# Attention over pixels: the scores of the later key chunks in two products of 128 rows and one of 34, and a fourth of the low halves of P on GpSimd

### What is the reference?

```python
t = jnp.einsum('bchw,oc->bohw', x, Wt) + bt[None, :, None, None]
Q = t[:, :LATENT]; V = t[:, LATENT:2 * LATENT]; K = t[:, 2 * LATENT:]     # each (B, 96, 4096) once flattened
score = jnp.einsum('bcq,bck->bqk', Qf, Kf) / jnp.asarray(RDK, x.dtype)    # RDK = 96 ** 0.5
index = jax.nn.softmax(score, axis=1)                                     # over the queries
out = jnp.einsum('bcq,bqk->bck', Vf, index).reshape(B, LATENT, H, W)
out = jnp.einsum('bchw,oc->bohw', out, Wd) + bd[None, :, None, None]
return out + x
```

### Which lines change?

For the seven later chunks the 96 + 96 + 98 = 290 rows of a tile's three products are put into two products of 128 rows and one of 34. For this, copies of rows of q_hi and k_hi are put by DMA under the rows of q_lo, q_hi, k_hi and k_lo (32 rows under the one pair, 30 and the two maximum rows under the other), and the last 34 rows lie in `q_third` and `k_third` twice, at partitions 0 and 64. TensorE now goes by fours of tiles: the full products of the first two, the 34-row products of all four in turn from the low and the high half of the rows, and the full products of the other two after the sums of one earlier tile; the sums and maxima of the four follow. The score banks of the later chunks are four (`y_bank` is the fourth), so the transposes and projections move to the ring of two banks of the maxima, behind the maxima of the fourth, fifth and sixth four of a pass. GpSimd makes `p_lo` of every fourth tile (the last of each four), `p_hi` and `p_lo` are rings of six, the maxima of a pass end one four before its end, and the preparation of the later keys is moved. The diff, cut to its core:

```diff
     S_RING = 3
+    FOUR = 4
     LO_AHEAD = 2
     M_RING = 2
-    P_RING = 5
+    P_RING = 6
     LAG = 2
+    IN_SECOND = (0, P - L - 2)
+    IN_FIRST = (IN_SECOND[1], IN_SECOND[1] + P - L)
+    THIRD = (IN_FIRST[1], L)
+    THIRD_ROWS = THIRD[1] - THIRD[0]
...
-    QK = [(name[0], int(name[1:])) for name in "k0 q0 q1 q2 q3 q4 q5 q6 q7 k1 k2 k3 k4 k5 k6 k7".split()]
+    QK = [(name[0], int(name[1:])) for name in "k0 q0 q1 q2 q3 q4 q5 q6 q7 k1 k2 k5 k6 k7 k3 k4".split()]
...
-            (3, 6): ("k", 5), (3, 11): ("k", 6), (3, 16): ("k", 7)}
+            (2, 9): ("k", 5), (2, 11): ("k", 6), (2, 13): ("k", 7)}
     FACTOR_AT = (2, 7)
-    WD_AT = (2, 9)
-    RAW_HI_AT = {(0, 0): ("q", 5), (0, 2): ("q", 6), (0, 4): ("q", 7), (0, 6): ("k", 1), (2, 8): ("k", 2),
-                 (2, 12): ("k", 3), (3, 2): ("k", 4)}
+    WD_AT = (3, 9)
+    RAW_HI_AT = {(0, 0): ("q", 5), (0, 2): ("q", 6), (0, 4): ("q", 7), (0, 6): ("k", 1), (2, 7): ("k", 2),
+                 (3, 1): ("k", 3), (3, 5): ("k", 4)}
     RAW_COPY_AT = {(0, 7): ("q", 4), (1, 2): ("q", 5), (1, 4): ("q", 6), (1, 6): ("q", 7), (2, 3): ("k", 1),
-                   (2, 10): ("k", 2), (2, 14): ("k", 3), (3, 3): ("k", 4)}
+                   (2, 8): ("k", 2), (3, 2): ("k", 3), (3, 6): ("k", 4)}
...
-    for p in range(FIRST - 1, LAST_PASS - 1):
-        end = BASE[p + 1] - BASE[p]
-        for i in range(QT // 2):
-            at = (p, end - 2 * AHEAD + 2 * i) if i < AHEAD else (p + 1, 2 * (i - AHEAD))
-            MAX_AT[at[0]][at[1]] = [(p + 2, 2 * i), (p + 2, 2 * i + 1)]
-    JOIN_AT = [BASE[p + 1] - BASE[p] - 2 * AHEAD - 1 for p in range(LAST_PASS)]
+    end = BASE[FIRST] - BASE[FIRST - 1]
+    for i in range(AHEAD):
+        MAX_AT[FIRST - 1][end - 2 * AHEAD + 2 * i] = [(FIRST + 1, 2 * i), (FIRST + 1, 2 * i + 1)]
+    FOURS = QT // FOUR
+    def maxima_of_four(p, b):
+        of, n = (p + 1, FOUR * (b + 1)) if b < FOURS - 1 else (p + 2, 0)
+        return [(of, n + i) for i in range(FOUR)] if of <= LAST_PASS else []
+    TURN_FOUR = 3
+    PROJECT_FOURS = (4, 5)
+    M_USES = [("max", n) for n in range(MAX_BASE[FIRST + 1] + FOUR)]
+    for p in range(FIRST, LAST_PASS + 1):
+        for b in range(FOURS):
+            M_USES += [("max", MAX_BASE[of] + n) for of, n in maxima_of_four(p, b)]
+            if b == TURN_FOUR:
+                M_USES.append(("turn", p - FIRST))
+            if b in PROJECT_FOURS:
+                M_USES.append(("project", HALVES * (p - FIRST) + PROJECT_FOURS.index(b)))
+    M_USE_AT = {use: u for u, use in enumerate(M_USES)}
...
-    TURN_AT = [QT - 8] * LAST_PASS + [6]
-    PROJECT_AT = [[QT - 5, QT - 1]] * LAST_PASS + [[10, 13]]
+    POOL_LO += [g for g in range(BASE[FIRST], TILES - 1) if (g - BASE[FIRST]) % FOUR == FOUR - 1]
...
-        y_sb = sb("y_sb", [CH, HALVES, CHUNK])
+        y_sb = x_stage[0:CH, CHUNKS - 2, :, :]
+        q_third, k_third = (v_all[0:P // 2 + THIRD_ROWS, :].bitcast(F16)[:, half * N:(half + 1) * N] for half in range(2))
...
+        later_s_bank = [s_bank[(BASE[FIRST] - S_RING + i) % S_RING] for i in range(S_RING)] + [y_bank]
...
+        def s_of(g):
+            return s_bank[g % S_RING] if g < BASE[FIRST] else later_s_bank[(g - BASE[FIRST]) % FOUR]
+        def m_of(*use):
+            return m_bank[M_USE_AT[use] % M_RING]
+        def wait_m_free(eng, *use):
+            u = M_USE_AT[use]
+            kind, n = M_USES[u - M_RING] if u >= M_RING else (None, 0)
+            if kind == "max":
+                eng.wait_ge(max_taken, n + 1)
+            elif kind == "turn":
+                eng.wait_ge(att_lo_done, n + 1)
+            elif kind == "project":
+                eng.wait_ge(y_done, n + 1)
+        def wait_later_s_free(eng, g):
+            at = g - BASE[FIRST]
+            if at == FOUR - 1:
+                eng.wait_ge(tile_copied, QK.index(("k", 7)) - FROM_PSUM + 1)
+            else:
+                wait_s_free(eng, g - (FOUR if at >= FOUR else S_RING))
...
-                    row = k_hi[L + r:L + r + 1, pass_cols(p)].rearrange("o (p t) -> o p t", t=KT)
+                    rows = k_hi[L + r:L + r + 1, pass_cols(p)] if p < FIRST else k_lo[L + r:L + r + 1, cols(p - FIRST + 1)]
+                    row = rows.rearrange("o (p t) -> o p t", t=KT)
                     sp.dma_start(row, max_rows[:, r, :]).then_inc(max_row_in, 16)
+            def pack(hi, lo, third, hi_cols, at, landed):
+                sp.dma_start(hi[L:P, hi_cols] if hi is k_hi else lo[L:P, at],
+                             hi[IN_FIRST[0]:IN_FIRST[1], hi_cols]).then_inc(landed, 16)
+                sp.dma_start(lo[LS:P, at] if hi is k_hi else hi[LS:P, at],
+                             hi[IN_SECOND[0]:IN_SECOND[1], hi_cols]).then_inc(landed, 16)
+                for half in range(2):
+                    sp.dma_start(third[half * P // 2:half * P // 2 + THIRD_ROWS, at],
+                                 hi[THIRD[0]:THIRD[1], hi_cols]).then_inc(landed, 16)
+            def pack_q(half):
+                sp.wait_ge(tile_hi_done, QK.index(("q", (half + 1) * CHUNKS // 2 - 1)) + 1)
+                sp.wait_ge(v_turned, CHUNKS // 2)
+                at = slice(half * N // 2, (half + 1) * N // 2)
+                pack(q_hi, q_lo, q_third, at, at, q_packed)
+            def pack_k(c):
+                sp.wait_ge(tile_hi_done, QK.index(("k", c)) + 1)
+                sp.wait_ge(v_turned, CHUNKS)
+                pack(k_hi, k_lo, k_third, pass_cols(c + FIRST - 1), cols(c), k_packed[c])
...
             for p in range(1, FIRST):
                 move_max_rows(p)
+                pack_q(p - 1)
+            pack_k(1)
             for c in range(CHUNKS):
                 if c + 1 < CHUNKS:
                     move_max_rows(c + FIRST)
+                if c + 2 < CHUNKS:
+                    pack_k(c + 2)
...
-            pool.wait_ge(wd_scaled, 1)
-            pool.wait_ge(wd_hi_done, 1)
-            nc.gpsimd.tensor_tensor(wd_lo[:, :], wd_in[:, :], wd_hi[:, :], ALU.subtract).then_inc(wd_done, 1)
             copy_lo("k", 2)
-            copy_lo("k", 3)
             for c in range(CHUNKS - 1):
-                if c == 1:
-                    for i in range(4, CHUNKS):
-                        copy_lo("k", i)
+                lo_tiles = [g for g in POOL_LO if BASE[c + FIRST] <= g < BASE[c + FIRST + 1]]
+                for g in lo_tiles[0:1]:
+                    pool_lo(g)
                 for half in range(2):
                     pool.wait_ge(acc_out[half], c + FIRST)
                 nc.gpsimd.tensor_tensor(acc_sb[:, :, 0:L], acc_sb[:, :, 0:L], acc_sb[:, :, L + 1:V2], ALU.add)\
@@ -526,12 +605,35 @@
                         nc.gpsimd.tensor_tensor(acc_sb[:, :, 0:L + 1], acc_sb[:, :, 0:L + 1],
                                                 acc_first[:, p, :, 0:L + 1], ALU.add).then_inc(first_added, 1)
                         pool.wait_ge(first_added, p + 1)
+                    for g in lo_tiles[1:2]:
+                        pool_lo(g)
...
+                if c == 0:
+                    for n, i in enumerate((5, 6, 7, 3, 4)):
+                        for g in lo_tiles[2 + n:3 + n]:
+                            if n == 4:
+                                pool.wait_ge(max_rows_done, 2 * (c + FIRST) + 4)
+                            pool_lo(g)
+                        copy_lo("k", i)
+                        if n == 1:
+                            pool.wait_ge(wd_scaled, 1)
+                            pool.wait_ge(wd_hi_done, 1)
+                            nc.gpsimd.tensor_tensor(wd_lo[:, :], wd_in[:, :], wd_hi[:, :], ALU.subtract)\
+                                .then_inc(wd_done, 1)
+                    for g in lo_tiles[7:]:
+                        pool_lo(g)
+                else:
+                    for n, g in enumerate(lo_tiles[1:], 1):
+                        if n == FOURS - 2 and c + FIRST < LAST_PASS:
+                            pool.wait_ge(max_rows_done, 2 * (c + FIRST) + 4)
+                        pool_lo(g)
...
-                    pe.wait_ge(max_taken, number - M_RING + 1)
+                    wait_m_free(pe, "max", number)
                 k = k_hi[0:L, max_cols(p)].rearrange("l (p t) -> l t p", t=KT)
-                nc.tensor.matmul(m_bank[number % M_RING][:, :], k[:, kt, :], q_hi[0:L, cols(qb)],
+                nc.tensor.matmul(m_of("max", number)[:, :], k[:, kt, :], q_hi[0:L, cols(qb)],
...
+            def full_scores(g, dst, begin, end, start, stop):
+                p = PASS_OF[g]
+                c = p - FIRST + 1
+                t = g - BASE[p]
+                q = slice(t * P, (t + 1) * P)
+                nc.tensor.matmul(dst, q_lo[:, q], k_hi[:, pass_cols(p).start + begin:pass_cols(p).start + end],
+                                 start=start, stop=False)
+                last = nc.tensor.matmul(dst, q_hi[:, q], k_lo[:, c * CHUNK + begin:c * CHUNK + end], start=False,
+                                        stop=stop)
+                if stop:
```

(161 more changed lines are left out.)

14 lines of the change are left out of this document (5 added, 9 removed).

### What does the profiler show before the change?

The page is one execution under the profiler, slowest core; times in us unless marked ns, Lnnn a source line. Parts: engine busy times, 40 slices in busy tenths (PEclk is TensorE's granted clock), DMA queues, the critical chain, the costliest instruction groups (busy, mean ns, idle before and its releaser), DMA issues.

```text
span 426.1 us, 10638 instructions; the slowest of 8 cores (424.8 to 426.1 us)
## 1 busy us (share of the span) xinstructions
PE 412.3 (97%) x3368; PEld 272.8 (64%) x3368; DVE 365.5 (86%) x625; ACT 318.6 (75%) x619; POOL 64.4 (15%) x69
## 2 busy tenths in 40 slices
PE   7989899999999999999999999999999999999995
PEld 6654456566666666676666666666666666766664
DVE  3968889999878999999989998899889989966555
ACT  3767769879877777777778677768776777788893
POOL 5432647333310010001000010001000100000000
PEclk9999999999999999999999999999999999999999
DMA  7800100000000020002000110002000200020201
GB/s 166 266 10 19 39 3 2 0 2 3 2 2 0 22 57 2 2 3 74 2 2 3 37 38 2 3 21 55 2 2 2 75 2 1 2 53 25 75 3 37
DMA packets 9732, 11.87 MB, mean 28 GB/s; under 512 B 3646, under 2 KB 4752, under 8 KB 9680
## 3 DMA queue, kind: packets, MB, share of 16 engines
q1 hardware_dynamic: 9492, 11.01, 9.7%
q10 hardware_dynamic: 188, 0.19, 0.2%
HBM read 7.81 MB, written 3.15 MB: 26 GB/s over the span
## 4 chain that ended last, share of the span: by engine, by line
PE 85%; DVE 5%; issue 3%; DMA 3%; SPq 3%; ACT 1%; DVEq 0%; ACTq 0%
PE acc_bank L678 29%; PE s_bank L640 12%; PE s_bank L653 12%; PE s_bank L641 12%; PE m_bank L550 12%; DVE part_max L996 4%; DMA x_stage<-x_parts 3%; SPq L371 2%; PE y_bank L728 1%; PE y_bank L727 1%; PE y_bank L726 1%; PE y_bank L714 1%; DVE p_lo L1110 1%; PE y_bank L611 0%; PE acc_bank L571 0%
## 5 line engine op out<-in xcount | busy, mean ns | idle before, releaser
L895 ACT ACTIVATE p_hi<-s_bank 128x512 f16<-128x512 f32 x255 | 151.4, 594 | 83.6 <-PE s_bank L653 83.4
L1110 DVE TENSOR_TENSOR p_lo<-s_bank,p_hi 128x512 f16<-128x512 f32 x247 | 169.6, 686 | 37.4 <-ACT s_bank L903 36.0
L996 DVE TENSOR_REDUCE part_max<-m_bank 128x1 f32<-128x512 f32 x256 | 172.8, 682 | 6.2 <-PE m_bank L550 5.7
L903 ACT ACTIVATE s_bank<-s_bank 128x512 f32<-128x512 f32 x247 | 147.2, 596 | 0.0
L678 PE MATMUL acc_bank<-v_ops,p_hi 128*128 128x193 f16 x1024 | 146.9, 246 | 0.1
L678 PE MATMUL acc_bank<-v_ops,p_lo 128*128 128x97 f16 x1024 | 140.9, 207 | 0.2 <-DVE p_lo L1110 0.2
L678 PEld LDWEIGHTS acc_bank<-v_ops,p_hi 128*128 128x128 f16 x1024 | 100.0, 98 | 14.4 <-issue 1.1
L678 PEld LDWEIGHTS acc_bank<-v_ops,p_lo 128*128 128x128 f16 x1024 | 98.8, 97 | 16.1 <-issue 4.5
L550 PE MATMUL m_bank<-q_hi,k_hi 96*128 96x512 f16 x256 | 97.2, 380 | 4.6 <-DVE part_max L996 4.4
L653 PE MATMUL s_bank<-k_hi,q_hi 98*128 98x512 f16 x255 | 97.0, 380 | 0.0
L640 PE MATMUL s_bank<-k_lo,q_hi 96*128 96x512 f16 x255 | 96.7, 379 | 0.1
(11 more groups left out here) (167 smaller groups left out, 268.2 us busy)
## 6 DMA issues: line engine op xcount, KB each, us to landing
x_stage<-x_parts SPq DMA_DIRECT2D x16, 256.0 KB, 8.1
y_sb<-x SPq DMA_DIRECT2D x8, 384.0 KB, 3.5
y<-y_sb SPq DMA_DIRECT2D x14, 192.0 KB, 2.1
y<-y_sb SPq DMA_DIRECT2D x4, 96.0 KB, 1.8
k_hi<-max_rows SPq DMA_DIRECT2D x20, 1.0 KB, 2.0
k_hi<-k_hi SPq DMA_DIRECT2D x2, 96.0 KB, 2.1
w_in<-w_parts ACTq DMA_DIRECT2D x1, 144.0 KB, 3.0
w_in<-w_parts SPq DMA_DIRECT2D x1, 144.0 KB, 3.2
```

The lines of the kernel that those rows point to most:

```text
L895: nc.scalar.activation(p_hi[:, g % P_RING, :], s, ACT.Exp, bias=P_SHIFT, scale=exp_scale)
L903: nc.scalar.activation(full, s, ACT.Exp, bias=P_SHIFT, scale=exp_scale).then_inc(p_done, 1)
L996: nc.vector.tensor_reduce(part_max[:, kt, qb:qb + 1], m_bank[number % M_RING][:, :], axis=AX.X, op=ALU.max).then_inc(max_taken, 1)
L1110: nc.vector.tensor_tensor(p_lo[:, g % P_RING, :], s_bank[g % S_RING][:, :], p_hi[:, g % P_RING, :], ALU.subtract).then_inc(p_lo_done, 1)
```

### What were the times without the change?

| what | value |
|---|---|
| time, median of 3 runs | 427.15 us (427.09 to 427.33) |
| the profiled execution's own time | 427.67 us |
| span of its slowest core | 426.1 us (cores: 424.8 to 426.1) |
| granted TensorE clock, mean of the cores | 0.994 to 1.000 |
| PE busy | 412.3 us, 97%, 3368 matmuls |
| DVE busy | 365.5 us, 86% |
| ACT busy | 318.6 us, 75% |
| POOL busy | 64.4 us, 15% |
| low halves of P on DVE | x247, 686 ns each |
| low halves of P on POOL (first pass only) | x8, 1154 ns each |
| maxima on DVE | x256, 682 ns each |

### What was predicted before the run?

TensorE was taken to set the time in the later chunks, ScalarE in the last pass. The sum was 427.2 - 22 (fours) + 1 (last pass) + 16 (bank waits) + 2 (late maximum rows) = 424 us, range 411 to 436.

### Did it help?

Slower: a run takes 3.4% more time than it did.

The changed kernel takes 441.83 us (441.54 to 442.1), the kernel before 427.17 us beside it (427.09 to 427.33): a ratio of 1.034, 95% interval 1.0325 to 1.036. It is 14.7 us slower.

A forecast was written before the change was run, and what follows sets the result against it.

The forecast's parts named there:

- A bank wait of 0.9 us, three times in each of six passes, 16 us: At transposes and projections: TensorE waits for the third maximum's bank, free near 6.0 us into the four; 16 us.
- Four tiles take 5.05 us instead of 5.52, 22 us less in 48 fours: TensorE's products in the six passes with maxima: 8 full products, 2 slots for thirds, 4 maxima, 2.04 us of sums.
- the halves overlap only in part, a four gains 0.2 us and the kernel takes 435 us: Strongest way to the other side, for the 34-row products: 0.2 us instead of 0.45, plus bank waits; slower had 0.38.
- In the last pass ScalarE sets the pace, 4.7 us a four, nothing gained or 1 us lost: Last pass: four pairs of activations take 4.1 us, next thirds wait 0.6 us more; 4.7 us against 4.6 before.
- 0 to 3 us for maximum rows that land late: At a pass's start, maximum rows that land late may cost 0 to 3 us; 2 us in the sum.
- The low halves that move to GpSimd are off the path: Later chunks: VectorE and GpSimd have room, so moving low halves does not affect the time; no term in the sum.

### Why was the prediction wrong?

The forecast was 424 us, slightly faster, with a range up to 436; the kernel takes 441.8, 14.7 more than the 427.2 before. Tiles are handled in fours here; a long four is one of the three in each of six passes that end in transposes or a projection, an ordinary four is one without them, and the thirds are the 34-row products. The main cause of the slower kernel is that transposes and projections were put on the two banks of the maxima, right behind four maximum products: TensorE stands about 1.0 us at each of 18 places until VectorE has read the third maximum, 17.9 us in all (with one maximum left out of each long four the kernel took 420.1 us, 21.8 less, of which 3.9 are the products left out). With VectorE merely reading that maximum one place earlier it took 430.8 us. Against this the new products give back only 11.0 us (with the old three whole products in the new order it took 452.8 us). Without the bank waits the change would stand at 441.8 - 17.9 = 424 us, a gain of about 3 us. The forecast had these waits in its sum, at 16 us; what made it miss is the other side of the sum, the gain that it put at 22 us.

- **A bank wait of 0.9 us, three times in each of six passes, 16 us: right in place and size**, 0.97 us in the trace and 17.9 us by the run. Its inner chain was wrong: the forecast let it begin with the scores' way through ScalarE. It begins with the first maximum product of the four, after which VectorE does six things in a row at 0.60 us each (217.96 to 220.96 us, then 0.68). ScalarE's second activation of the third tile ran from 219.44 to 220.05 us, and the low half that needs it began only at 220.37 us, so the chain of the forecast would have ended some 0.2 us earlier. Making the four 0.22 us longer ahead of that product (whole thirds of 96 rows) also lengthened the long fours by 0.22, though ScalarE began 0.1 us earlier. That the size came out right was luck: the bank came free 6.3 us after the four began, where the forecast had 6.0 (its own terms make some 5.8), and TensorE wanted it after 5.4 us, where the forecast had 5.05.
- **Four tiles take 5.05 us instead of 5.52, 22 us less in 48 fours: this step failed.** An ordinary four takes 5.35 us against 5.51, so 48 of them gain 7.7 us; these 14 us are most of the 17.8 by which the forecast missed. Two product times for four thirds was counted as if nothing stood at the borders. The two halves do run side by side (the last of the four starts 0.23 us after the first; with all four in one half it started 0.66 us after and the kernel took 462.1 us). But going from 128-row to 34-row products and back, the weights are loaded only after the products before them have been streamed, 0.1 us each way, 0.2 us a four, 48 times 0.2 = 10 us. The runs agree: the kernel with all thirds in one half and the one with whole thirds of 96 rows both run four products in a row, the first with these borders and the second without, and they differ by 9.3 us (462.1 and 452.8). The rest, 0.07 to 0.1 us a four, is by the start times the fourth maximum, which waits for VectorE's reading of the second (second to third maximum product 0.72 us, third to fourth 0.80 us, with the same work between them); no run tried it alone.
- **Or the halves overlap only in part, a four gains 0.2 us and the kernel takes 435 us: the right suspicion about the size of the gain, the wrong mechanism.** Of the 0.43 us that the pairing saves in a four 0.20 is missing, by the borders and not by the overlap.
- **In the last pass ScalarE sets the pace, 4.7 us a four, nothing gained or 1 us lost: right in the pace**, 4.76 us in the four undisturbed fours (its rows give 4.0 us for the four pairs of activations and not 4.1); but the pass is 0.5 us shorter than before up to its last tile but one.
- **0 to 3 us for maximum rows that land late: about 1 us**, one wait of 1.1 us for that DMA in the whole trace.
- **The low halves that move to GpSimd are off the path: right in that no wait of TensorE names GpSimd's low halves, wrong in that the move would be worth nothing.** With the share given back to VectorE the kernel took 476.6 us (some 7 of the 34.7 us more are a granted clock that fell to half behind the longer waits). The share also frees the fourth score bank early, since its float32 exponential goes to SBUF.
- **What the forecast left out**: the last three key tiles are made in the third pass now, since their bank becomes a score bank. That pass is 4.0 us longer, and the next is 0.6 us shorter, although it holds three bank waits of its own; set against the 2.1 us that another pass pays, the move costs about 1.4 us. This was read from the start times and not tried alone.

As a sum, from the runs: 427.2, and 17.9 for the waits at the shared banks, minus 11.0 for the halved thirds, leaves 434.1; the other 7.7 us (the same figure as above by chance) come with the order and the banks of four. Of them, by the start times, some 3 us are 48 fours at 5.58 us (with whole thirds) instead of 5.51, 1.4 us the moved key tiles, 1 us the step from one pass to the next (5.57 us) and 1 us the maximum rows that land late; the rest stays open.

The Trainium skill bears on the thirds. In "TensorE: Matmul & The Clock Gate", Part 3, "The mechanism", products of different row groups overlap, with starts some 4 ns apart. The trace agrees: the two 34-row products of a pair start 3 to 4 ns apart in an ordinary four and go in one product's time. The same section says that "LDWEIGHTS overlaps with in-flight MATMULs only when row_grp differs". Read by itself this isn't what was measured, and the measurement decides: loads of 96 or 98 rows at the same rows as the running product are hidden (with whole thirds, the load at 214.44 us under the product that started at 214.43), and so are 34-row loads among 34-row products of one half. Only where 128-row and 34-row products meet does the load wait for the product before it, and the next product starts 0.1 us late.

### What carries over to other kernels?

Before an operation is moved to a ring of banks that another engine empties, count what that engine has in its queue before it empties the bank that the operation will get: on the bottleneck engine a ring of two means waiting for the last reading but one, and its place in the other engine's order is worth as much as the bank (here one place was 11 us). Small products packed into parts of the array pay a border when they stand between full ones (here 0.1 us at each end); the fewer and longer such groups are, the more is left of the saving, and the saving is to be sized with the border, 0.43 - 0.20 us here. And a change that gives a small gain in many places and a wait in few is to be summed by both counts: 48 times 0.16 us against 18 times 1.0.

### What was not expected of the hardware?

A weight load that changes the number of rows in use from 128 to 34 or back started only 0.30 us after the product before it had started, where a load that keeps the form starts 0.01 us after it; the product behind it started 0.31 us after the one before instead of 0.22. So it was in all 40 fours between 150 and 390 us (17.0 us of idle loading time at each border, 0.42 us each). Two products of 34 rows, at partitions 0 and 64, with 512 columns each, ran in 0.22 to 0.23 us together, without loss. And with TensorE's waits at the transposes grown from 1.0 to 1.8 us, as GpSimd's share went back to VectorE, the granted clock fell to 0.5 (1.2 GHz) six times on the slowest core of that run; in the changed kernel it stayed at 1.0 up to 434 us.
